# Four-way chunk states, state products in halves ahead of the numerators, transposed router logits and three directly summed tiles, in a linear-attention and expert block

### What is the reference?

```python
x = x + attn(layernorm(x));  x = x + ffn(layernorm(x))      # 4 x 512 x 128

# attn: q, k, v = split(x @ qkv_w.T + qkv_b) into 16 heads of 8
q = relu(q) + 1e-6;  k = relu(k) + 1e-6
kv = cumsum(einsum('bhld,bhle->bhlde', k, v), axis=2)
num = einsum('bhld,bhlde->bhle', q, kv)
den = maximum(einsum('bhld,bhld->bhl', q, cumsum(k, axis=2)), 1e-6)
out = (num / den) @ out_w.T + out_b

# ffn: probs = softmax(x @ router_w.T) over 8 experts, the two largest per token
out = sum over the two of  prob * (gelu(x @ w1[e].T) @ w2[e].T)       # hidden width 512
```

### What does the change do?

The chunk states are computed for four groups of 32 feature columns instead of two of 64, so that their outputs are a quarter as wide as the feature axis, and the value layout, the state mask and the copies on VectorE follow. The products of the states with q are taken out of the numerators into a step of their own (from_before), which runs ahead of a batch's first numerator in two halves of 64 output rows. The logits are computed with the router weights, padded to 32 columns, as the stationary operand; ScalarE copies the result and one transpose turns it back by token. DIRECT goes from 4 to 3, WARM_UP from 20 to 17, the transposes of the front wait tile by tile, and the order of the steps is written anew on all engines (below it is cut to TensorE's first and last part and a piece of VectorE's).

```diff
-
-VW = M * GW + GW
+VW = HD + TB * G * GW
...
-DIRECT = 4
+DIRECT = 3
...
-WARM_UP = 20
+WARM_UP = 17
...
-        w_rt = sb("w_rt", [P, E])
+        w_rt = sb("w_rt", [P, P // TB])
+        logT = sb("logT", [P, P])
...
-        v_exp = sb("v_exp", [P, 2, TB * G * VW])
-        odd = sb("odd", [P, TB - 1, 2 * GW])
+        v_exp = sb("v_exp", [P, 2, M * VW])
+        odd = sb("odd", [P, TB - 1, GW])
...
-                pe.wait_ge(s_xn1, TB * (b + 1))
                 for t in range(TB):
+                    pe.wait_ge(s_xn1, TB * b + t + 1)
                     mm = pe.transpose(ps[:, XT_B[b], P * t:P * t + P], xn[:, t], cs["ident"])
...
-                v_by_tile = v_diag(b).rearrange("p (t h) e -> p t h e", t=TB)
-
+                v_by_tile = v_diag(b).rearrange("p m (t g) e -> p t g m e", t=TB)
 
                 def outer(t, first, last, n):
-                    for r in range(0, G, 2):
-                        v = v_by_tile[0:n, t, M * r:M * r + 2 * M].unsqueeze(1).to_broadcast([n, last - first, 2 * M, HD])
-                        mm = pe.matmul(ps[GW * r:GW * r + 2 * GW, STATE_B[b], 2 * GW * first:2 * GW * last].rearrange(
-                            "p (c h e) -> p c h e", c=last - first, e=HD),
-                            k_tok[0:n, t, GW * r:GW * r + 2 * GW], v, start=(n == C and t == 0), stop=True,
+                    for g in range(G):
+                        v = v_by_tile[0:n, t, g].unsqueeze(1).to_broadcast([n, last - first, M, HD])
+                        mm = pe.matmul(ps[GW * g:GW * g + GW, STATE_B[b], GW * first:GW * last].rearrange(
+                            "p (c m e) -> p c m e", c=last - first, m=M),
+                            k_tok[0:n, t, GW * g:GW * g + GW], v, start=(n == C and t == 0), stop=True,
                             skip_group_check=True)
                     return mm
 
...
+            def from_before(b):
+
+
+                pe.wait_ge(s_state, 2 * (b + 1))
+                pe.wait_ge(s_q, b + 1)
+                if b > 0:
+                    pe.wait_ge(s_att, 2 * b)
+                for c in range(1, CHUNKS):
+                    for r in range(2):
+                        here = slice(2 * GW * r, 2 * GW * r + 2 * GW)
+                        pe.matmul(ps[here, NUM_B + c % 2, C * (c // 2):C * (c // 2) + C], states[:, b % 2, slot(c), here],
+                                  qT[:, b % 2, C * c:C * c + C], start=(c <= 2), stop=False, skip_group_check=True)
+
             def numerator(b, t):
 
                 n = TB * b + t
                 if t == 0:
-                    pe.wait_ge(s_state, 2 * (b + 1))
                     pe.wait_ge(s_v, b + 1)
-                    pe.wait_ge(s_q, b + 1)
-                    if b > 0:
-                        pe.wait_ge(s_att, 2 * b)
-                for half in range(2):
-                    c = 2 * t + half
-                    if c > 0:
-                        pe.matmul(ps[:, NUM_B + half, C * t:C * t + C], states[:, b % 2, slot(c)], qT[:, b % 2, C * c:C * c + C],
-                                  start=True, stop=False, skip_group_check=True)
                 pe.wait_ge(s_sc, n // 2 + 1)
                 for m in range(M):
                     for g in range(G):
                         for half in range(2):
                             mm = pe.matmul(ps[GW * g:GW * g + GW, NUM_B + half, C * t:C * t + C],
                                            v_block(b, half, m, t, g), scores[C * half:C * half + C, n // 2 % 2, g, t % 2, m],
-                                           start=(m == 0 and 2 * t + half == 0), stop=(m == M - 1), skip_group_check=True)
+                                           start=False, stop=(m == M - 1), skip_group_check=True)
                 mm.then_inc(s_num, 1)
...
-            def back_logits(b):
+            def logits_by_expert(b):
+
+
                 pe.wait_ge(s_x2T, b + 1)
                 for t in range(TB):
-                    mm = pe.matmul(ps[:, LOGIT_B[b], E * t:E * t + E], xn2T[:, P * t:P * t + P], w_rt[:],
-                                   start=True, stop=True)
-                mm.then_inc(s_lgp, 1)
+                    mm = pe.matmul(ps[32 * t:32 * t + 32, LOGIT_T_B[b], 0:P], w_rt[:], xn2T[:, P * t:P * t + P], start=True,
+                                   stop=True)
+                mm.then_inc(s_lgtp, 1)
+
+            def back_logits(b):
+                pe.wait_ge(s_lgt, b + 1)
+                pe.transpose(ps[:, LOGIT_B[b], P:2 * P], logT[:], cs["ident"]).then_inc(s_lgp, 1)
...
@@ -544,14 +547,20 @@
             def back_x2T(b):
                 act.wait_ge(s_x2Tp, b + 1)
                 if b > 0:
+                    act.wait_ge(s_lgtp, b)
+                act.copy(xn2T[:], ps[:, X2T_B[b]]).then_inc(s_x2T, 1)
+
+            def logits_by_expert(b):
+                act.wait_ge(s_lgtp, b + 1)
+                if b > 0:
                     act.wait_ge(s_lgp, b)
-                act.copy(xn2T[:], ps[:, X2T_B[b]]).then_inc(s_x2T, 1)
+                act.copy(logT[:], ps[:, LOGIT_T_B[b], 0:P]).then_inc(s_lgt, 1)
 
             def back_logits(b):
                 act.wait_ge(s_lgp, b + 1)
                 if b > 0:
                     act.wait_ge(s_rt, ROUTE * (b - 1) + 13)
...
             for _ in range(WARM_UP):
                 pe.matmul(ps[:, NUM_B], ones[:], ones[:].unsqueeze(1).to_broadcast([P, TB, P]), start=True, stop=True)
             front_transpose(0)
+            front_q(0)
             front_k(0)
-            front_q(0)
             front_v(0)
+            pe.wait_ge(s_xT, 1)
             front_transpose(1)
             keys_by_token(0)
-            pe.wait_ge(s_xT, 1)
             front_k(1)
-            front_q(1)
             score(0, 0)
+            den_sum(0)
             pe.wait_ge(s_k, 2)
-            den_sum(0)
-            pe.wait_ge(s_q, 2)
             chunk_states(0)
             pe.wait_ge(s_den, 1)
             front_v(1)
             score(0, 1)
+            from_before(0)
             numerator(0, 0)
             pe.wait_ge(s_v, 2)
             pe.wait_ge(s_state, 1)
             replicate_rden(0)
             numerator(0, 1)
             pe.wait_ge(s_rdr, 1)
+            front_q(1)
+            pe.wait_ge(s_rdr, 1)
             front_transpose(2)
...
             back_rank(1)
-            pe.wait_ge(s_den, 4)
-            back_out(2)
-            score(3, 0)
-            pe.wait_ge(s_x2, 3)
+            numerator(2, 3)
             chunk_states(3)
-            score(3, 1)
-            numerator(3, 0)
             pe.wait_ge(s_rt, ROUTE * 1 + 14)
             pe.wait_ge(s_tab, TAB_AT[0] + 1)
+            back_out(2)
+            score(3, 1)
+            from_before(3)
+            numerator(3, 0)
+            pe.wait_ge(s_x2, 3)
             pe.wait_ge(s_state, 7)
             replicate_rden(3)
+            numerator(3, 1)
+            numerator(3, 2)
             pe.wait_ge(s_rdr, 4)
             back_transpose(2)
-            numerator(3, 1)
-            back_logits(2)
-            numerator(3, 2)
             numerator(3, 3)
             pe.wait_ge(s_rdr, 4)
+            logits_by_expert(2)
+            pe.wait_ge(s_x2T, 3)
+            back_logits(2)
+            pe.wait_ge(s_lg, 3)
+            back_out(3)
+            pe.wait_ge(s_lgt, 3)
             count_rows(1)
             back_rank(2)
-            pe.wait_ge(s_lg, 3)
-            back_out(3)
             rows_in(0, 0, 0)
             rows_in(1, 1, 0)
             up(0, 0)
             pe.wait_ge(s_w2, 16)
             for j in range(0, 2):
                 tile(j)
+            pe.wait_ge(s_rt, ROUTE * 2 + 14)
+            pe.wait_ge(s_tab, TAB_AT[1] + 1)
+            back_transpose(3)
             up(3, 3)
             rows_in(4, 4, 0)
+            logits_by_expert(3)
+            down(2, 2)
+            back_logits(3)
+            for j in range(3, 5):
+                tile(j)
             pe.wait_ge(s_x2, 4)
-            back_transpose(3)
-            back_logits(3)
-            down(2, 2)
-            tile(3)
-            up(5, 5)
-            rows_in(6, 6, 0)
-            pe.wait_ge(s_rt, ROUTE * 2 + 14)
-            pe.wait_ge(s_tab, TAB_AT[1] + 1)
             count_rows(2)
             back_rank(3)
...
                 else:
                     dve.wait_ge(s_num, TB * (b - 1))
-                dve.tensor_tensor(v_diag(b), ps[:, VALUE_B[b]].rearrange("p (h e) -> p h e", e=HD),
-                                  bv[:].rearrange("p t (h e) -> p (t h) e", e=HD), ALU.add).then_inc(s_v, 1)
+                dve.tensor_tensor(v_diag(b), ps[:, VALUE_B[b]].rearrange("p (r m e) -> p m r e", m=M, e=HD),
+                                  bv[:].rearrange("p t (g m e) -> p m (t g) e", m=M, e=HD), ALU.add).then_inc(s_v, 1)
 
             def scan(b):
                 dve.wait_ge(s_keps, b + 1)
...
             def by_head(b, src, first, last):
                 n = last - first
-                heads = cs["same_head"].rearrange("p (r c) -> p r c", r=2).unsqueeze(1).to_broadcast([P, n, 2, 2 * GW])
```

(198 more changed lines are left out.)

88 lines of the change are left out of this document (40 added, 48 removed).

### What did one profiled run look like?

One profiled execution on the slowest core, in us unless ns is written; L12 is line 12 of the kernel. 1 busy time (PEld: TensorE's weight loads), 2 busy tenths in 40 slices (PEclk: granted clock), 3 DMA queues, 4 the chain that ended last, 5 costly groups with the idle time before them and its releaser, 6 DMA issues.

```text
span 180.1 us, 7003 instructions
## 1 busy us (share of the span) xinstructions
PE 163.4 (91%) x2499; PEld 138.1 (77%) x2499; DVE 122.1 (68%) x416; ACT 78.8 (44%) x150; POOL 89.3 (50%) x94
## 2 busy tenths in 40 slices
PE   7888999999989979792998979988999999999992
PEld 2453786578856865482897879987999999999982
DVE  7798791898884985987767647777444444446674
ACT  2178456457377213650366634333344344353310
POOL 6337440023024877770267447777777555456200
PEclk9999999999999997998599969999999999999999
DMA  5999800000000111111221124432344332106674
GB/s 153 274 317 426 312 21 4 4 4 4 4 2 19 52 47 50 47 49 45 63 60 61 48 61 119 107 113 67 97 115 118 100 99 63 51 28 188 182 216 133
DMA packets 19905, 17.66 MB, mean 98 GB/s; under 512 B 2589, under 2 KB 18335, under 8 KB 19616
## 3 DMA queue, kind: packets, MB, share of 16 engines
q1 hardware_dynamic: 17728, 13.03, 24.4%
q0 software_dynamic: 2144, 4.19, 7.0%
HBM read 10.91 MB, written 6.55 MB: 97 GB/s over the span
## 4 chain that ended last, share of the span: by engine, by line
PE 69%; DVE 18%; issue 6%; ACT 2%; DVEq 2%; POOL 2%; ACTq 0%; POOLq 0%
PE ps L834 17%; PE ps L849 17%; PE ps L747 4%; PE ps L724 4%; PE ps L872 4%; PE ps L694 3%; PE ps L774 3%; PE ps L741 2%; PE ps L825 2%; PE ps L717 2%; DVE q_exp L1076 2%; DVE w1e L1307 2%; DVEq L1304 1%; PE ps L662 1%; DVE x L1470 1%
## 5 line engine op out<-in xcount | busy, mean ns | idle before, releaser
L849 PE MATMUL ps<-w,hid 128*128 x312 | 42.6, 281 | 2.7 <-ACT hid L571 1.2
L439 POOL DMA_INDIRECT results<-ys,dest x35 | 35.5, 1013 | 18.7 <-DVE ys L1325 8.9
L424 POOL DMA_INDIRECT sorted_rows<-rows,slots x32 | 31.8, 994 | 24.4 <-DVE rows L1203 16.2
L834 PE MATMUL ps<-xsT,w1e 128*128 128x128 f32 x312 | 42.7, 282 | 0.1
L849 PEld LDWEIGHTS ps<-w,hid 128*128 128x128 f32 x312 | 38.7, 195 | 3.4 <-issue 3.4
L834 PEld LDWEIGHTS ps<-xsT,w1e 128*128 128x128 f32 x312 | 39.3, 198 | 0.7 <-ACT xsT L565 0.5
L565 ACT COPY xsT<-ps 128x128 f32<-128x128 f32 x39 | 10.3, 266 | 43.3 <-PE ps L825 43.3
L1307 DVE COPY w1e<-w 128x512 f32 x39 | 17.5, 448 | 16.9 <-issue 12.2
L571 ACT ACTIVATE hid<-ps 128x512 f32<-128x512 f32 x39 | 23.4, 601 | 3.0 <-PE ps L834 2.4
L1325 DVE TENSOR_SCALAR ys<-ps,xs 128x128 f32<-128x128 f32 x39 | 13.5, 347 | 16.5 <-PE ps L849 16.5
L528 ACT ACTIVATE scores<-ps 128x2048 f32<-128x2048 f32 x8 | 15.0, 1877 | 11.6 <-PE ps L724 11.6
(11 more groups left out here) (138 smaller groups left out, 239.6 us busy)
## 6 DMA issues: line engine op xcount, KB each, us to landing
xs<-sorted_rows SPq DMA_DIRECT2D x39, 65.5 KB, 1.9
w<-w1T SPq DMA_DIRECT2D x1, 2048.0 KB, 10.3
w<-w2T SPq DMA_DIRECT2D x1, 2048.0 KB, 14.7
q_exp<-results SPq DMA_DIRECT2D x8, 256.0 KB, 4.9
x_tok<-x SPq DMA_DIRECT2D x4, 256.0 KB, 3.4
out<-x SPq DMA_DIRECT2D x3, 256.0 KB, 3.8
results<-ys,dest POOLq DMA_INDIRECT x35, 2.3
sorted_rows<-padding SPq DMA_DIRECT2D x8, 65.5 KB
```

Of the source, the lines that this page charges most:

```text
L424: pool.indirect_dma_start(out=sorted_rows[:, :], out_offset=bass.IndirectOffsetOnAxis(ap=slots[:, t, k:k + 1], axis=0), in_=rows[:, t, k, ...
L439: pool.indirect_dma_start(out=results[:, :], out_offset=bass.IndirectOffsetOnAxis(ap=dest[t][:, 0:1], axis=0), in_=ys[t][:], in_offset=Non ...
L834: mm = pe.matmul(ps[:, HID_B + t % 2, P * c:P * c + P], w1e[t % W1S][:, P * c:P * c + P], xsT[t % 2][:], start=True, stop=True)
L849: mm = pe.matmul(ps[:, RES_BS[t % 2], 0:D], hid[t % 2][:, P * c:P * c + P], w2[:, bass.ds(w + D * c, D)], start=(c == 0), stop=(c == HC - 1))
```

### What were the times without the change?

| what | value |
|---|---|
| time, median of 3 runs | 180.09 us (179.84 to 183.41) |
| profiled execution: its own time, and its span | 181.85 us, 180.1 us |
| TensorE busy (matmul) | 163.4 us, 91% of the span |
| TensorE weight load, busy | 138.1 us, 77% |
| VectorE busy | 122.1 us, 68% |
| ScalarE busy | 78.8 us, 44% |
| GpSimd busy | 89.3 us, 50% |
| chain that ended last | TensorE 69%, VectorE 18%, issue 6% |
| granted TensorE clock, mean | 0.96 |

### What was predicted before the run?

It took TensorE to be busy almost without a break until the expert tiles near 89 us, as far as VectorE keeps up. Gains of 5, 0.89 and 0.3 us gave 180.1 - 6.2 = 173.9 us, range 170.0 to 178.5.

### Did it help?

Faster: a run takes 1.4% less time than it did.

The change made the kernel 1.4% faster: 178.29 us against 181.39 us (medians of 11 runs each), ratio 0.9863 with a 95% interval of 0.9821 to 0.9905. On another chip, where it was run again beside the experiments, the ratio was 0.9941 (0.9899 to 0.9983). The forecast was 173.9 us.

The account below looks back on a forecast made before the run.

Parts of the forecast that it names:

- What the products would save: TensorE, per batch: chunk states 0.6 us saved, products with states 1.1, logits 0.3; together 2.0, 8 us over four batches.
- I count 5 of the 8 us: Attention before the expert tiles: 5 of TensorE's 8 us saved reach the end, since VectorE leads from 57 us on.
- The long wait for the chosen experts: TensorE waited 3.3 us in one go for the chosen experts; the new order removes it, output product put ahead.
- One brought tile less, 0.9 us: At the end: dropping one brought tile takes 0.89 us off TensorE.
- the forecast's rival case: VectorE and ScalarE deliver late, short idles bring low clock, thirty-sixth tile's late results hold last sums: 181.5 us; slower 0.07.
- three fewer warm-up products: Warm-up products on TensorE: three fewer give perhaps 0.3 us.

### Why was the prediction wrong in size?

The forecast was a gain of 6.2 us, most of it from shorter products on TensorE; 2.5 us were measured (1.37% of 181.4 us). The main cause is that the time saved on TensorE became idle time on TensorE. In the first 88 us it was busy 5.6 us less and idle 15.2 us for 9.6, and the first products of the expert tiles began 1.07 us earlier. With the old, longer products put back and all else as in the new kernel they began at 87.79, 88.33 and 88.84 us in three traces, with the shorter products at 87.93 and 88.12 us (at 87.14 us with a fourth brought tile); the means lie some 0.6 us apart.

The times bear this out on one chip of two. There the kernel with the old products put back reached a ratio of 0.9913 (0.9864 to 0.9962) to the kernel before, and the new kernel 0.9941 (0.9899 to 0.9983). On the other chip it reached 1.0013 (0.9945 to 1.0082), and the new kernel with a fourth brought tile 0.9837 (0.9725 to 0.9949), so that some gain from the shorter products isn't excluded there. The shorter products alone, in the old order, made the kernel 1.4% slower (1.0144, 1.0074 to 1.0215).

**What the products would save: about right.** The forecast wanted 0.8 us for a batch's chunk states, 0.8 for the products with states and some 0.7 for the logits; the trace has 0.86, 0.96 and 0.73 us. (For the old products with states it put 1.9 us; its own terms add up to 2.07, and the trace before has 1.8 to 2.0.) TensorE's busy time in the first 88 us fell by 5.6 us.

**"I count 5 of the 8 us": the step that failed.** The forecast let 5 of the 8 us that TensorE would save reach the end, because TensorE was busy almost without a break ahead of the experts; 3 us were taken off for VectorE. The high busy share was read as a limit. At the start of the experts about 0.6 us is left of it, and the traces show two places where the rest goes.

- TensorE gave back some 2 us of it at once, in gaps that each ended some 2.5 us after a transfer of instructions had started. The change cuts the same work into more and shorter products and puts the products with states ahead of the numerators, so that these follow each other without a pause. The products of the numerators then had gaps of 3.7 us in all, for 0.1 us of idle time before and 0.2 us with the old products in the same order. The gaps are about 126 products apart, or multiples of that, with one transfer of instructions (16 KB) for each 125.5 to 127 products, each ends 2.2 to 2.8 us after the start of such a transfer, and when the whole program was shifted by 58 products, three of the five moved by 58 products into other steps. Between the first gap and the second, 127 products took 3.7 us (24.31 to 28.00 us) with the gap in it, while the same products at full pace need 2.2 us; in the shifted program two gaps in a row ended 3.67 us apart. So in this stretch the number of products set the pace, and not their width. The effect on the path: behind the first two gaps (2.3 us) the output product of batch 0 began at 34.80 us, with the old products at 32.35 and 32.88 us. From there to the ranks of batch 1 (the products that number each expert's rows) the shorter products won this back: 68.19 us, for 68.18 and 68.66 us. A run without the gaps was not made, so how much of the saving would have come through is open.
- From there to the experts the path runs over other engines. After the routing of batch 1, ended by VectorE at 70.2 us, come eight transfers by GpSimd, the last of which lands at 83.65 us, and the loads of the first two tiles, until TensorE takes the second one's rows at 87.67 us. The new order itself starts these transfers later, at 70.99 us for 67.97 us before, as it puts the ranks of batch 1 behind other products of TensorE (68.19 us for 65.19 us). Half a us less on this path would have made VectorE's routing of batch 2 the limit, as it was in a second profile of the new kernel.

**The long wait for the chosen experts: half right.** Putting batch 3's output product ahead of it cut the wait from 3.3 to 1.8 us and did not remove it, because VectorE's routing of batch 2 ends no earlier (85.5 us before, 85.8 us after).

**One brought tile less, 0.9 us: right on TensorE, uncertain at the end.** A brought tile is one whose result a product on TensorE takes to its tokens; the others go through DRAM. The thirty-sixth result now goes that way, and in the trace VectorE waited 1.46 us for loaded results at the very end, as the forecast's rival case had it. With four tiles in the new kernel the wait was gone and the time the same (178.28 us). The three fewer warm-up products, put at 0.3 us, showed nothing: the first transposes began at 7.78 us after and at 7.52 us before.

**Where the measured gain lies, by the two traces.** The spans differ by 2.3 us. The first expert products begin 1.07 us earlier (87.93 for 89.00 us). From there to the second products of the last tile it is 2.7 us less, 0.9 of it the dropped brought tile. The rest is about one place, before and then after (TensorE's timeline):

```profile
104.57 2.07 PE L849 MATMUL ps<-w,hid 128*128 x8 [1.24 <-ACT hid L571]
106.44 1.66 PE L834 MATMUL ps<-xsT,w1e 128*128 128x128 f32 x8
```

```profile
106.67 1.15 PE L874 MATMUL ps<-w,hid 128*128 x8 [0.57 <-DVE ys L1359]
107.66 1.06 PE L859 MATMUL ps<-xsT,w1e 128*128 128x128 f32 x8
```

Before, TensorE waited 1.24 us for ScalarE among the early tiles, and the next products ran at a granted clock of 0.50 (between 104.5 and 106.4 us; 2.07 us where the later groups take 1.06). The new order puts batch 3's logits and ranks between other tiles, and the wait is half as long and the clock stays up (1.00 from 106.6 us on). It is the order that does this: the wait was 0.56 us with the old products in the new order, and 1.24 us with the new products in the old one. At the end 1.4 us are lost again in the wait for the loaded results: 1.07 + 2.68 - 1.45 = 2.3. That the new order, with the new logits, the dropped brought tile and the shorter warm-up, has this gain without the shorter products is shown by the runs of one chip; the fourth brought tile put back left the time the same, and which of the other parts does it is read from the traces and was not tried one by one.

### What carries over to other kernels?

A high busy share of an engine does not say that its work sets the end: follow the chain of waits from the next stage's first instruction back, count a saving only where a saved step stands in it, and ask which other path ends just behind. Splitting products into narrower ones trades columns for instructions, and where dozens of short products follow each other the instructions' own supply can be the limit, as here, where 127 products took 3.7 us that need 2.2, so look at what pace the shortest group runs and for gaps marked as issue. When two things change together, run each alone against the same kernel before, and on the same chip: here one had the gain on one chip and none on another, and the other by itself was a loss.

### What did the runs show of the hardware that was not expected?

- In the kernel after TensorE had one transfer of instructions (16 KB: 22 packets, 0.36 MB) for each 125.5 to 127 products between its issue gaps. 127 products whose work takes 2.2 us were followed by a gap of 1.48 us; the five gaps were of 0.4 to 1.5 us, and each ended 2.2 to 2.8 us after the start of such a transfer. With the program shifted by 58 products three gaps kept their places in the count of TensorE's products (345, 976 and 1859 products ahead of them in both traces) and fell into other operations.
- VectorE's expansions of q took 3.81 us for four while GpSimd ran three operations beside them, 2.79 us with one, and 1.67 us alone in batch 0. Why they do, the traces do not show.
- In one run with the old products in the new order TensorE, after idle times of 0.69 and 1.00 us near the start, was granted a clock of 0.56 between 14.8 and 16.8 us (1.90 us for a product group of 1.11), and the 1.05 us lost there stayed until the end of the attention. In the kernel after it was idle for 0.85 and 1.00 us at the same places and kept 1.00, so not every short idle time is followed by a stretch at a low clock, as the forecast's rival case would have it, and the length of the idle times alone does not tell the two apart.
